# A fused window-attention and grapher kernel on one core: keys' product first, the first quarter's scores by halves, and two products moved to other PSUM banks

## The edit

1. For block 0 TensorE makes the keys' product ahead of the queries' product.
2. The scores of quarter 0 are handled by halves of the groups (bank 0, then bank 1): VectorE adds the bias to 384 columns, takes six maxima, and does the same for the other 384; GpSimd subtracts each half when its maxima are there. `biased_ready` is raised with the second half's add, `diff_ready` once, with the second half's subtraction.
3. The w1 product of chunk 6 is written to banks 2 and 3 instead of 6 and 7, without its wait for `h_doubled`; `direct_h(1)`, which uses banks 2 and 3, waits for `h_doubled` >= 7.
4. The wf2 product of chunk 7 is written to banks 0 and 1 instead of 6 and 7, without its wait for `yo_ready`; `finish(7)` reads there.

```diff
+        first_biased, first_max_ready = sem("first_biased"), sem("first_max_ready")
...
         def h_bank(n):
-            return 6 if n < NCH - 1 else 4
+            return {NCH - 2: 2, NCH - 1: 4}.get(n, 6)
+
+        def result_bank(c):
+            return 6 if c < NCH - 1 else 0
...
             centre(2)
-            for t in range(3):
+            for p, done in enumerate((first_max_ready, max_ready)):
+                pool.wait_ge(done, 1)
+                l = g.tensor_tensor(diff[:, 0].rearrange("q g w n -> q (g w) n")[:, 2 * NH * p:2 * NH * (p + 1)],
+                                    biased[:, 0].rearrange("q (g n) -> q g n", n=WT)[:, 2 * NH * p:2 * NH * (p + 1)],
+                                    mx[:, 0, 2 * NH * p:2 * NH * (p + 1)].unsqueeze(2)
+                                    .to_broadcast([128, 2 * NH, WT]), ALU.subtract)
+            l.then_inc(diff_ready, 1)
+            for t in (1, 2):
                 subtract_max(t)
...
             turn_xhat(0)
+            pe.wait_ge(xs_ready, 1)
+            pe.wait_ge(rows_in, 16)
+            make_k(0)
             make_q(0)
-            make_k(0)
             make_v(0, 5)
...
                 pe.wait_ge(x2_ready, n + 1)
-                if n < NCH - 1:
+                if n < NCH - 2:
                     wait(pe, h_doubled, n)
...
-                    l = mm(bank(OUT_BANKS[half])[lanes(b), HALF:CH], wt("wf2"),
+                    l = mm(bank(result_bank(c) + half)[lanes(b), HALF:CH], wt("wf2"),
...
                 c = NCH - 1
-                pe.wait_ge(yo_ready, c)
                 for half in range(2):
...
-            for c in range(2):
-                direct_h(c)
+            direct_h(0)
+            pe.wait_ge(h_doubled, NCH - 1)
+            direct_h(1)
...
+            def first_max():
+
+                dve.wait_ge(scores_made, 1)
+                for p in range(2):
+                    scores_of = biased[:, 0, 2 * NH * WT * p:2 * NH * WT * (p + 1)]
+                    l = v.tensor_tensor(scores_of, bank(p, 2 * NH * WT), wt("rpb"), ALU.add)
+                    if p:
+                        l.then_inc(biased_ready, 1)
+                        dve.wait_ge(biased_ready, 1)
+                    else:
+                        l.then_inc(first_biased, 1)
+                        dve.wait_ge(first_biased, 1)
+                    v.tensor_reduce(mx[:, 0, 2 * NH * p:2 * NH * (p + 1)],
+                                    scores_of.rearrange("q (g n) -> q g n", n=WT), AX.X, ALU.max)\
+                        .then_inc(max_ready if p else first_max_ready, 1)
...
             dve.wait_ge(rpb_in, 16)
-            row_max(0)
+            first_max()
             row_max(1)
...
-                src, dst = two_banks(6, HALF), by_halves(yo[:, c % 2, :], 0)
+                src, dst = two_banks(result_bank(c), HALF), by_halves(yo[:, c % 2, :], 0)
```

## The program it belongs to

```python
attn = einsum("bhnd,bhmd->bhnm", q * scale, k) + bias + mask   # windows of 8x8, 3 heads of 8
out  = softmax(attn) @ v                                       # then projected, rolled back
x    = shortcut + out
y    = layernorm(x)                                            # over channels
y    = conv3x3_depthwise(pin_w @ y)                            # 24 -> 126 channels
x    = x + pout_w @ (gelu(y[:63]) * y[63:])
```

```python
h  = bn(w1 @ x)
xj = max over even shifts of (h - roll(h))
g  = gelu(bn(wg @ concat(h, xj)))
x3 = bn(w2 @ g) + x
out = wf2 @ gelu(wf1 @ x3 + bf1) + bf2
```

## Where the time went without the edit

| | us |
|---|---|
| median of 3 runs | 233.95 (233.3 to 235.31) |
| the profiled execution, its own time | 234.66 |
| its span, first to last instruction | 232.9 |
| TensorE matmuls busy | 211.2 (91%) |
| VectorE busy | 159.1 (68%) |
| ScalarE busy | 136.9 (59%) |
| GpSimd busy | 127.1 (55%) |
| mean granted TensorE clock | 0.983 |

### Its profile

The page is one execution under the profiler, slowest core; times in us unless marked ns, Lnnn a source line. Parts: engine busy times, 40 slices in busy tenths (PEclk is TensorE's granted clock), DMA queues, the critical chain, the costliest instruction groups (busy, mean ns, idle before and its releaser), DMA issues.

```text
span 232.9 us, 8582 instructions
## 1 busy us (share of the span) xinstructions
PE 211.2 (91%) x3634; PEld 110.3 (47%) x3634; DVE 159.1 (68%) x282; ACT 136.9 (59%) x226; POOL 127.1 (55%) x164
## 2 busy tenths in 40 slices
PE   7759899999999999978899999997999958999970
PEld 4327666676758676656554444443333312222230
DVE  4587969698998989795756765334378688755321
ACT  3547676777868696843344343333266665989870
POOL 8245948476969879693989982224210000336342
PEclk9999999999999999997999999999999999999996
DMA  5950000220121462564536378677400001344212
GB/s 172 291 140 3 3 3 6 43 67 3 48 63 41 121 251 68 197 218 149 198 102 247 117 222 216 214 213 243 160 3 0 4 3 34 76 104 101 62 37 68
DMA packets 12540, 25.09 MB, mean 108 GB/s; under 512 B 6617, under 2 KB 8161, under 8 KB 10774
## 3 DMA queue, kind: packets, MB, share of 16 engines
q1 hardware_dynamic: 11606, 23.16, 33.0%
q0 software_dynamic: 896, 1.38, 2.7%
HBM read 18.63 MB, written 3.15 MB: 94 GB/s over the span
## 4 chain that ended last, share of the span: by engine, by line
PE 82%; DVE 7%; issue 4%; POOL 2%; ACT 2%; DMA 1%; POOLq 0%; DVEq 0%
PE psum L657 13%; PE psum L658 12%; PE psum L602 10%; PE psum L613 7%; PE psum L631 6%; PE psum L846 4%; PE psum L562 4%; PE psum L648 3%; PE psum L558 3%; PE psum L826 3%; PE psum L804 3%; PE psum L817 2%; PE psum L569 2%; PE psum L585 2%; PE psum L742 2%
## 5 line engine op out<-in xcount | busy, mean ns | idle before, releaser
L501 POOL TENSOR_TENSOR diff<-biased,mx 128x768 f32<-128x768 f32 x32 | 47.2, 1475 | 24.7 <-DVE mx L1133 23.6
L1129 DVE TENSOR_TENSOR biased<-psum,pk 128x768 f32<-128x768 f32 x32 | 30.5, 953 | 13.2 <-PE psum L602 13.0
L1248 DVE TENSOR_TENSOR gated<-psum,gel 64x512 f32<-64x512 f32 x32 | 22.1, 694 | 25.2 <-ACT gel L1017 25.1
L320 POOL DMA_DIRECT2D out<-yo x28 | 14.3, 517 | 44.6 <-DVE yo L1350 44.6
L1017 ACT ACTIVATE gel<-psum 64x512 f32<-64x512 f32 x32 | 18.9, 592 | 31.3 <-PE psum L658 31.3
L941 ACT ACTIVATE pt<-psum 128x768 f32<-128x768 f32 x32 | 25.9, 809 | 17.1 <-PE psum L613 16.9
L657 PE MATMUL psum<-sta,pk 108*128 108x512 f32 x64 | 33.7, 608 | 1.2 <-issue 1.2
L658 PE MATMUL psum<-stb,pk 108*128 108x512 f32 x64 | 32.7, 592 | 0.0
L1133 DVE TENSOR_REDUCE mx<-biased 128x12 f32<-128x768 f32 x32 | 30.5, 953 | 1.1
L602 PE MATMUL psum<-kmv,stq 32*64 32x192 f32 x512 | 28.8, 340 | 1.0 <-DVE kmv L1235 1.0
L631 PEld LDWEIGHTS psum<-val,pt 128*32 128x32 f32 x1536 | 17.3, 112 | 11.6 <-issue 10.8
(11 more groups left out here) (105 smaller groups left out, 339.4 us busy)
## 6 DMA issues: line engine op xcount, KB each, us to landing
sta<-scratch SPq DMA_DIRECT2D x24, 288.0 KB
stb<-scratch SPq DMA_DIRECT2D x24, 288.0 KB
xtok<-xt SPq DMA_DIRECT2D x8, 192.0 KB, 4.3
xin<-xw SPq DMA_DIRECT2D x8, 192.0 KB, 5.5
x<-x1s SPq DMA_DIRECT2D x28, 48.0 KB
out<-yo POOLq DMA_DIRECT2D x28, 48.0 KB, 2.0
pk<-pack SPq DMA_DIRECT2D x1, 827.5 KB, 7.4
scratch<-ytok SPq DMA_DIRECT2D x4, 192.0 KB, 5.0
```

Source lines behind the costliest of these rows:

```text
L501: g.tensor_tensor(diff[:, t % 2].rearrange("q g w n -> q (g w) n"), scores_of, mx[:, t % 2].unsqueeze(2).to_broadcast([128, 4 * NH, WT]), ...
L1129: v.tensor_tensor(biased[:, slot].rearrange("q (p s) -> q p s", p=2), banks, wt("rpb").unsqueeze(1).to_broadcast([128, 2, 2 * NH * WT]), A ...
L1248: v.tensor_tensor(gated[64 * (b % 2):64 * (b % 2) + 64, b // 2, c * CH:(c + 1) * CH], bank(u % 4)[64:128], gel[:, u % 4, :], ALU.mult).the ...
```

## A guess before measuring

TensorE was taken to bound the kernel, holding 82% of the chain, with gaps at start, hand-over and tail. Gains of 0.67 + 0.59 + 1.10 = 2.36 us took the median from 233.95 to 231.6, range 230.5 to 233.0.

## Timing with the edit

The kernel now needs 1.0% less time.

| | before | after |
|---|---|---|
| median, us | 234.73 (231.47 to 238.62, 22 runs) | 232.63 (229.94 to 236.38, 22 runs) |
| ratio, 95% interval | | 0.9896 (0.9857 to 0.9935) |
| profiled execution, us | 234.66 | 230.8 |
| its span, us | 232.9 | 228.9 |

The ratio leaves disturbed runs out, which the medians don't; it is 1.04% or 2.4 us of 234.73. The forecast was 2.36 us, 231.6 in a range of 230.5 to 233.0. The interval of the ratio, 0.65% to 1.43%, is wide: it fits anything from 1.5 to 3.4 us, so the parts have to be read from local rows. The pair of profiled executions differs by 4.0, and the first question is which part of that is the change.

The account below looks back on a forecast made before the run.

Parts of the forecast that it names:

- Keys first: At the start, keys ready one product earlier, so first scores start at 11.96 instead of 12.83: gain 0.87 us.
- The cover on VectorE and ScalarE: At the start, VectorE idle for earlier key copies and ScalarE's query copy done before the last of them; 0.1 us left.
- Halves: First quarter's scores by halves: first turning 0.43 us earlier, but second scores wait longer, for the second half's add.
- Edits one and two together: At the start, everything behind the second turning of scores 0.67 us ahead; bounds 0.3 and 1.28.
- w1's banks: At the hand-over from convolution to grapher, the w1 product no longer waits for ScalarE's copy: gain 0.59 us, bounds 0.25 and 0.74.
- The cover of the direct products: At the hand-over, the second chunk's direct products end at 190.88, before the near products at 191.51: 0.63 us spare, no cost.
- Last output product: At the tail, the last product no longer waits for VectorE's finish of chunk 6: gain 1.10 us, bounds 0.3 and 1.26.
- Sum: Whole kernel: 0.67 + 0.59 + 1.10 = 2.36 us, median from 233.95 to 231.6.
- Rival A: GpSimd in the middle or image 3's transfers hold the time, so the 0.67 us head start is lost: 232.3; chance 0.14.
- The clock step: In the middle, waits of scores for GpSimd give TensorE half clock for 3.4 us, costing 1.4 us; moved pauses may escape it.
- Rival D: The middle's low clock stretch is missed because the gate's window runs freely: 231.6 - 1.4 = 230.2; chance 0.10.
- Rival E: New short waits at the start or hand-over bring more low clock stretches, up to 1.6 us each: 234.8 with two; chance 0.04.

Follow-up runs that it names:

- keys alone: Kernel before with only block 0's keys' product put ahead of the queries'; median 235.96 us, ratio 0.9957 to the kernel before.
- second scores by banks: Kernel after, with bank 0 of the second quarter's scores waiting only for the first half's add; median 232.53 us, ratio 0.988 to the kernel before.
- the records shifted: Kernel after with eight tiny products, 32 TensorE records, added ahead of the first turning; one execution, 231.7 us.
- banks, and masks later: As second scores by banks, with GpSimd's second subtraction in block 6 ahead of masks and gain; median 232.01 us, ratio 0.9867 to the kernel before.
- fifth zero product: Kernel after with a fifth product of zeros at the start, ahead of the first turning; median 231.38 us, ratio 0.9869 to the kernel before.
- load moved: Kernel after with the load of image 0's second half issued some 12 us later; median 233.33 us, ratio 0.9982 to the kernel before.
- half load later: Kernel after, halves undone, GpSimd's block 6 subtraction ahead of masks, half of image 0's second load about 10 us later; 232.53 us, ratio 0.9887.

## Review

### Why the prediction was right, and where it was not

**Keys first**, forecast 0.87: measured 0.87 from P, at the first scores and, with the halves undone, at the second turning. The cover on VectorE and ScalarE held.

**Halves.** The adds took 0.56, the maxima 0.55 and the subtractions 0.83, as taken from the 128x384 rows. The first turning was forecast at 16.1 and came at 16.31, the second at 19.10 and 19.31, with the wait for `diff` that was named. The second scores stood 0.29 for `biased_ready`. Edits one and two together were forecast at 0.67: they brought 0.64 from P and 0.57 from A, and the difference between the two lies ahead of the keys' product (P is at A + 5.51 after and A + 5.44 before). What the forecast didn't say, though its numbers held it: 0.67 is less than 0.87, so the halves cost time, 0.23 by the runs.

**w1's banks**, 0.59 forecast and 0.66 measured. The 0.07 more lies at the w1 product itself: it starts 0.74 after `x2` starts, where the forecast had 0.69 and 0.14 of reaction. From there on the steps are those of before, ScalarE 0.77 behind the product (0.76 before) and the near product 3.87 behind ScalarE (3.86). The cover of the direct products was forecast at 0.63 and is 0.48, mostly because the second one took 1.09, not half of 1.95.

**Last output product**, 1.10 forecast; 1.15 at the stores and 1.23 at the end, since the eight issues took 3.31 instead of 3.39. The forecast took a value between 0.90 and the 1.26 at which VectorE is free; the second was nearly reached.

**Sum**: 2.36 forecast, 2.5 by the local rows, 2.4 by the ratio. That the last two agree so well is in part luck, given the interval. Nor did all of the head start arrive in this pair. In the raw times the kernel after is 0.46 ahead at the second turning and 0.50 at 61 us, but 0.28 from 62 to 101 us. Rival A said that GpSimd or image 3's transfers would take it. GpSimd did not: it went in one step, at a pause marked "issue" in the timeline of the kernel after, where the kernel before has none.

```profile
61.95 0.45 PEld L624 LDWEIGHTS psum<-pk,diff 64*128 64x128 f32 x12 [0.25 <-issue]
```

It stands at record 2753, the start of an instruction block, so it is likely a small one of the pauses for instructions. Image 3's transfers do hold TensorE at 160.9, but the last of its loads were also issued 1.31 earlier than before (154.90 against 156.21), by about the 1.37 that the convolution was ahead, so here they took no lead away. Against variations of one or two us in the middle the time can't tell how often this happens.

**The clock step was wrong.** "In the middle, where scores wait for GpSimd, TensorE gets the lower clock": the clock fell at 105.41, near the end of the pause of 1.97, and that pause was TensorE without instructions, inside a run of value products. The wait for GpSimd shows only where no such pause came first, with 1.05 to 1.12 us. Rival D (the low stretch is missed) came true in the profiled execution, with a pause of 1.56 still there: its length alone didn't decide. Over the profiles, pauses in the middle of 1.33, 1.35, 1.43, 1.50, 1.56 and 1.59 passed without a fall, and at 1.35, 1.56, 1.57, 1.57, 1.79 and 1.97 the clock fell. At image 3's first product 1.86 brought a fall (keys alone) and 1.87 none (second scores by banks). The rule of the Trainium skill (TensorE: Matmul & The Clock Gate, "What's actually happening") that the gate's windows run freely agrees with these rows, which do not show the windows themselves. Rival E (low clock at the start) came true in single executions of other versions, as shown below, not in the median. That the clock did not make the gain is seen by comparing executions of like clock, in the last section: 2.3 us.

### What to carry to other kernels

Where two products feed different engines from one input, make first the one whose consumers take longest; it was worth 0.87 here and cost no wait. Splitting an operation helped only the first consumer here: look up which semaphore moves to the second half and who stands behind it in the other queues. In a hand-written order it pays to give the last product of a kernel banks of its own, so that it doesn't wait for the readers of the one before: more than 1 us in 233 here. And a pause in the middle of like instructions that wait for nothing need not be a wait for data: count the records before looking for a releaser.

### What the hardware showed beyond that

**Instructions as a resource.** Beside the pauses told so far, the kernel after has 1.35 at 5313, the records shifted 0.37 at 4801, and these stand at records 193 + 256k, in us:

| version | 4033 | 4801 | 5057 |
|---|---|---|---|
| keys alone | 1.43 | 0.85 | - |
| keys alone, second profile | - | 1.79 | - |
| w1 bank undone | 0.92 | - | - |
| output bank undone | - | - | 1.33 |
| second scores by banks | 0.67 | 0.58 | - |
| banks, and masks later | 0.61 | - | 1.57 |
| fifth zero product | 1.50 | 1.35 | - |

Halves undone, load moved and half load later have none. The reads themselves confirm the theory. Each began while TensorE was in the block ahead of the one that it brings (at the earliest 29 records ahead of that block's start, at the latest 251 records into it, half of them within 52), so I pair them in order. In the kernel before, the read for 5057 began at 103.16, late, 194 records in; it took 1.06, like others, and TensorE went on 1.37 behind its end. At the eighteen pauses of over 0.3 us in the fourteen profiles TensorE went on 1.28 to 1.64 behind the end of the block's read, and at none of the 392 block starts did it go on sooner. So a late read made each of them; why it began late is open. The DMA share from 100 to 104 us was 0.74 in the kernel before and 0.53 in the kernel after, and both paused. The Trainium skill (Runtime: NRT & Kernel Launch, "Instruction fetch mechanics") gives blocks of 16 KiB or 256 instructions, as counted here, and calls the cost of crossing to a new one "mostly hidden"; these rows show up to 1.97 us.

**The clock and the spread.** The low stretches within TensorE's work lasted 3.41 us at 0.50, two of them at the start 6.83. Of the 22 runs of the kernel after, the nine with a mean granted clock of 0.993 or more have a median of 230.43, the seven with 0.986 or less 233.39. Of 60 executions of the kernel before, timed beside the experiments on three chips, the eight with 0.993 or more have a median of 232.72: at like clock the change is worth 2.3 us. At the start the low clock came in four of fourteen profiles, where TensorE stood 0.80, 0.95, 1.11 and 1.23 us between the zero products and the first turning; here the case with half a load later:

```profile
7.27 0.61 PE L584 MATMUL psum<-pk,xhat 128*96 128x128 f32 x4 [1.11 <-DVE xhat L1128]
```

```profile
8.80:15.50 6.70, 6.70 (x48) 3.44 (x52) 3.09 (x5) 2.98 (x9) 1.08 (x2) 0.50 0.88 209
```

About as long a pause (1.09 with the records shifted) passed there without a fall. It cost 1.5 us at the first scores where one stretch fell and 2.7 where two did (P + 4.91 and P + 6.17 against P + 3.45). A change of 1% in this kernel is thus less than what one such stretch and its pause do to a single execution, and only local rows can tell its parts.

**Row groups side by side.** The sixteen matmul records of one quarter's scores take 0.88 us when four groups of 32 rows work side by side; eight of them take 0.87 when only two groups do.
